# A graph layer with expert routing on one core: 40 edge groups in 16 steps instead of 20, four expert tiles after the last routing, and an earlier place for some loads and scatters

### Which function is being tuned?

```python
xn = layernorm(x)                                   # x: 3125 x 256, f32
# relational graph part: 50000 edges sorted by dst, 8 relations, block-diagonal weights
msg = xn[src] * edge_weight[:, None]
agg = segment_sum(msg, edge_type * N + dst)         # per relation
gnn = einsum('rnbi,rbio->nbo', agg, W_rel)
# linear attention over all 3125 tokens, layer norm, gelu MLP 256-256-256, layer norm
mix = layer_norm(mlp(x1) + x1)                      # x1 = layer_norm(attention(xn) + xn)
x = x + gnn + mix
# mixture of experts: 8 experts, top 2, 256-1024-256
f = layernorm(x)
top_w, top_i = top_k(f @ Wg + bg, 2)
out = x + sum_e w[:, e] * (gelu(f @ W1[e] + b1[e]) @ W2[e] + b2[e])
```

### What was edited?

The 40 groups are spread over 16 steps (two or three groups in each). Four more steps have no group; each engine runs them behind its part of the last dispatch. The scatters of dispatches 0 to 2 stand behind the gathers of groups 40, 49 and 55. Pool's adds are placed by the new steps, 13 of them ahead of the last gather in place of 16. The constants are loaded once the gathers of groups 0 and 1 have landed; the edge groups in the key stage stand two tiles later against the keys. The weights of the first two visits are issued in the last round once the plan is ready, and the wait for `mix_done` moves from the end of `mix_out` into the next group's first add.

```diff
+EDGE_STEPS = 16
+POST = 4
-STEPS = (NG - EARLY) // BLK
+STEPS = EDGE_STEPS + POST
...
+def first_group(n):
+    return EARLY + (NG - EARLY) * n // EDGE_STEPS
...
 def sent_group(d):
-    return EARLY + BLK * 5 + 1 + LEAD if r is None else KG + RB * (r + 3) + 1 + 4
+    return first_group(6) - 1 + LEAD if r is None else KG + RB * (r + 3) + 1 + 2
...
# sync engine
+            for s in range(CONSTS_BEHIND):
+                sp.wait_ge(gathered[s], 16 * GT)
             sp.dma_start(vecs[:, :, :], a["vecs"][:, 0:4, :]).then_inc(const_loaded, 16)
...
+            load_step(EDGE_STEPS + 1)
             sp.wait_ge(counts_ready, 3)
             for e in range(X):
...
+                if e == X // 2 - 1:
+                    load_step(EDGE_STEPS + 2)
+            for n in range(EDGE_STEPS + 3, STEPS):
+                load_step(n)
+            load_tile(PAD_ROW, STEPS, 0)
...
# Pool
-                n, r = divmod(q - EARLY - LEAD, BLK)
-                if n >= 0 and r == BLK - 1:
-                    add(n)
-            for n in range((NG - EARLY - LEAD) // BLK, STEPS - 1):
-                add(n)
+                for n in range(EDGE_STEPS - 1):
+                    if q == min(first_group(n) + LEAD + 1, NG - 1):
+                        add(n)
...
             pool.sem_inc(all_sent, 1)
-            add(STEPS - 1)
+            for n in range(EDGE_STEPS - 1, STEPS):
+                add(n)
...
# ScalarE, in the last round
+                if i == ROUNDS + 1:
+                    act.wait_ge(plan_ready, 1)
+                    early_weights(0)
+                    early_weights(1)
...
# PE and DVE, key stage
-                if t % 2 == 0:
-                    group(t // 2)
+                if t >= KEYS_AHEAD and t % 2 == 0:
+                    group((t - KEYS_AHEAD) // 2)
...
# PE, steps (DVE and ScalarE alike)
+                groups = range(first_group(n), first_group(n + 1)) if n < EDGE_STEPS else ()
                 up(n, w1, 0)
-                group(q)
+                for q in groups[:1]:
+                    group(q)
...
                 turn(n + 1, 0)
-                group(q + 1)
+                for q in groups[1:]:
+                    group(q)
...
                 down(n, w2, 0)
...
             pe.wait_ge(total_made, 1)
             total(turn_bank)
+            for n in range(EDGE_STEPS, STEPS):
+                step(n)
...
# DVE
-                dve.wait_ge(mix_done, tiles_mixed(i))
...
+                    edges(KG + RB * (i + 1), mixed=tiles_mixed(i - 2) if i >= 2 else 0)
...
+            for n in range(EDGE_STEPS, STEPS):
+                step(n)
+            early_result(STEPS - 1, visited[VISITS - 1])
...
             dve.wait_ge(counts_ready, 3)
+            dve.wait_ge(added[0], 16 * (STEPS - 1))
             turned(0, 1)
```

More of the change, by code:

```diff
@@ L40 @@
 CONSTS = 15
+CONSTS_BEHIND = 2
+KEYS_AHEAD = 2
 LAST_ROWS = 64
@@ L407, in _, with load_step @@
             sp.wait_ge(plan_ready, 1)
-            for n in range(STEPS):
+            def load_step(n):
                 load_tile(sp.value_load(steprow[0:1, n // VT, n % VT:n % VT + 1], min_val=0, max_val=PAD_ROW), n, 0)
+            for n in range(EDGE_STEPS + 1):
+                load_step(n)
                 if n == 1:
                     store_group(LAST_D)
-            load_tile(PAD_ROW, STEPS, 0)
             cnt = sp.alloc_register("sp_count")
@@ L428, in _ @@
                 sp.dma_start(slot_dram[bass.ds(n + e * CAP, P), :], padrows[:, :]).then_inc(pads_sent, 16)
+                if e == X // 2 - 1:
+                    load_step(EDGE_STEPS + 2)
+            for n in range(EDGE_STEPS + 3, STEPS):
+                load_step(n)
+            load_tile(PAD_ROW, STEPS, 0)
+            sp.wait_ge(tile_turned[0], STEPS + 1 + ONE)
+            sp.wait_ge(meta_ready[0], STEPS + 1 + ONE)
             sp.wait_ge(pads_sent, 16 * X)
@@ L688, in _, with early_weights @@
             act.wait_ge(const_loaded, 16 * CONSTS)
+            e_reg = act.alloc_register("act_expert")
+            def early_weights(v):
+                act.load(e_reg, visite[0:1, v:v + 1])
+                load_weights(act.snap(e_reg, min_val=0, max_val=X - 1), v % 2)
             for i in range(ROUNDS + 2):
                 stage = [i - r if r is not None else None for _, r in DISPATCH]
+                if i == ROUNDS + 1:
+                    act.wait_ge(plan_ready, 1)
+                    early_weights(0)
+                    early_weights(1)
                 for d in range(LAST_D):
@@ L715, in _ @@
                         turned(d, 2)
[L716 to L723, removed]
             act.activation(table_use[:, :], eps[:, :], ACT.Gelu)
@@ L736, in gelus, with step @@
                        .then_inc(act_ready[seg], 1)
-            for n in range(STEPS):
+            visited = {}
+            def step(n):
                 v = n // VT
@@ L741, in _ @@
                     act.load(e_reg, visite[0:1, v:v + 1])
-                    e = act.snap(e_reg, min_val=0, max_val=X - 1)
-                gelus(e, n, 0)
+                    visited[v] = act.snap(e_reg, min_val=0, max_val=X - 1)
+                gelus(visited[v], n, 0)
                 if n == 1:
@@ L759, in _ @@
                         load_weights((v + 2 - VISITS) % 2, v % 2)
+            for n in range(EDGE_STEPS):
+                step(n)
             act.load(cnt, latei[0:1, 0:1])
@@ L773, in expert @@
                     act.reg_add(k, k, 1)
-            act.activation(table_use[:, :], eps[:, :], ACT.Gelu)
+            for n in range(EDGE_STEPS, STEPS):
+                step(n)
             act.reg_mov(k, 0)
@@ L975, in _ @@
             last.then_inc(g_turned, 1)
+            group(KG - 1)
             pe.wait_ge(b2c_ready, 1)
@@ L1079, in _ @@
                     pe.wait_ge(weights_loaded[v % 2], 32 * (v // 2 + 1))
-                q = EARLY + BLK * n
+                groups = range(first_group(n), first_group(n + 1)) if n < EDGE_STEPS else ()
                 up(n, w1, 0)
-                group(q)
+                for q in groups[:1]:
+                    group(q)
                 if n == 2:
@@ L1199, in add_pair, with edges @@
                 dve.tensor_tensor(row, row, banks[:, bass.ds((p + 1) % 2, 1), 0:C], ALU.add).then_inc(pair_added, 1)
-            def edges(q, stored=0):
+            def edges(q, stored=0, mixed=0):
                 if q % BLK == 0:
@@ L1220, in edges @@
                         dve.wait_ge(out_stored, 16 * stored)
+                        alone(dve)
+                    if mixed:
+                        dve.wait_ge(mix_done, mixed)
                         alone(dve)
@@ L1470, in _ @@
             for t in range(NT):
-                if t % 2 == 0:
-                    edges(t // 2)
+                if t >= KEYS_AHEAD and t % 2 == 0:
+                    edges((t - KEYS_AHEAD) // 2)
                 if t + 1 < NT:
@@ L1480, in _ @@
             last.then_inc(gs_ready, 1)
+            edges(KG - 1)
             dve.wait_ge(b2_made, 1)
@@ L1522, in _ @@
                 if i + 1 < ROUNDS + 2:
-                    edges(KG + RB * (i + 1))
+                    edges(KG + RB * (i + 1), mixed=tiles_mixed(i - 2) if i >= 2 else 0)
                 for d, (g, _) in enumerate(DISPATCH):
@@ L1564, in _ @@
             ch_m = Chain(dve, dve_m)
+            dve.wait_ge(mix_done, NT)
             dve.wait_ge(plan_ready, 1)
@@ L1568, in _, with step @@
             e_regs = (e_reg, dve.alloc_register("dve_expert_odd"))
-            e = None
-            for n in range(STEPS):
+            visited = {}
+            def step(n):
                 v = n // VT
@@ L1573, in _ @@
                     dve.load(e_regs[v % 2], visite[0:1, v:v + 1])
[L1574 to L1578, removed]
+                    visited[v] = dve.snap(e_regs[v % 2], min_val=0, max_val=X - 1)
+                groups = range(first_group(n), first_group(n + 1)) if n < EDGE_STEPS else ()
+                for q in groups[:1]:
+                    edges(q, EARLY_D if n == 0 else 0)
                 if n:
-                    early_result(n - 1, last_e)
+                    early_result(n - 1, visited[(n - 1) // VT])
                 dve.wait_ge(meta_ready[0], n + (1 + ONE))
-                weight_chosen(ch_m, e, n % 2)
-                edges(q + 1)
+                weight_chosen(ch_m, visited[v], n % 2)
+                for q in groups[1:]:
+                    edges(q)
                 turned(n + 1, 0)
@@ L1589, in _ @@
                     place_early(chosen[LAST_D], LAST_D, DISPATCH[LAST_D][0], turn_bank)
+            window(LAST_D, DISPATCH[LAST_D][0])
+            for n in range(EDGE_STEPS):
+                step(n)
             add_pair(dve.snap(pair, min_val=0, max_val=NG * NT))
@@ L1624, in _ @@
                 place_rows(ch, d, b, mask, JUNK + EARLY_D * 2 * LG * P)
-            early_result(STEPS - 1, e)
-            assert ch_m.n == STEPS * M_STEPS
             alone(dve)
@@ L1638, in _ @@
```

(4 more changed lines are left out.)

### What did one profiled run look like?

The page is one execution under the profiler, slowest core; times in us unless marked ns, Lnnn a source line. Parts: engine busy times, 40 slices in busy tenths (PEclk is TensorE's granted clock), DMA queues, the critical chain, the costliest instruction groups (busy, mean ns, idle before and its releaser), DMA issues.

```text
span 1065.5 us, 19234 instructions
## 1 busy us (share of the span) xinstructions
PE 880.8 (83%) x5024; PEld 754.5 (71%) x5025; DVE 523.9 (49%) x1878; ACT 322.4 (30%) x744; POOL 557.4 (52%) x585
## 2 busy tenths in 40 slices
PE   4885799897788676864999999999619999999995
PEld 2443677676667565753888888888519989899994
DVE  4663344587778786874545444344312222222221
ACT  2443122143335233330222222222204333333432
POOL 4453777577555177577777777776141121212211
PEclk9999899999899898887899999999759999999998
DMA  8889433233322133237466666675331452524221
GB/s 293 348 336 324 139 106 106 82 105 104 104 70 75 41 110 119 68 106 264 138 190 184 199 188 207 220 218 180 114 107 31 114 168 60 165 62 114 35 40 21
DMA packets 57435, 150.58 MB, mean 141 GB/s; under 512 B 11463, under 2 KB 34519, under 8 KB 49368
## 3 DMA queue, kind: packets, MB, share of 16 engines
q0 software_dynamic: 29072, 65.35, 23.4%
q1 hardware_dynamic: 22336, 44.64, 11.7%
q10 hardware_dynamic: 5960, 39.80, 10.0%
HBM read 105.60 MB, written 44.15 MB: 141 GB/s over the span
## 4 chain that ended last, share of the span: by engine, by line
PE 61%; DVE 18%; issue 7%; DMA 5%; DVEq 3%; POOL 2%; ACTq 2%; ACT 2%; SPq 1%; POOLq 0%
PE banks L1052 17%; PE banks L1044 16%; PE banks L849 14%; PE banks L811 4%; DVE oh L1217 3%; PE banks L872 2%; DVE scratch L1303 2%; DVE scratch L1277 2%; PE banks L801 1%; DMA ln2b<-in_vecs 1%; PE banks L1031 1%; DVE acc L1199 1%; DMA ys<-expert_rows 1%; PE banks L865 1%; DVE scratch L1312 1%
## 5 line engine op out<-in xcount | busy, mean ns | idle before, releaser
L517 POOL DMA_INDIRECT ys<-rel_messages,idx x392 | 378.0, 964 | 154.1 <-issue 125.7
L849 PE MATMUL banks<-ys,oh 128*128 128x256 f32 x976 | 248.3, 404 | 61.4 <-DVE oh L1217 60.3
L734 ACT ACTIVATE ys<-banks,eb1T 128x128 f32<-128x128 f32 x432 | 155.2, 367 | 360.4 <-PE banks L1044 335.6
L849 PEld LDWEIGHTS banks<-ys,oh 128*128 128x128 f32 x976 | 188.2, 201 | 104.5 <-issue 80.2
L1217 DVE TENSOR_SCALAR oh<-iota,dstf,ew 128x128 f32 x488 | 143.5, 361 | 88.7 <-issue 36.8
L565 POOL DMA_INDIRECT out<-scratch,toki x34 | 52.6, 1548 | 210.0 <-DVEq L1666 195.6
L1044 PE MATMUL banks<-ys,xnT 128*128 128x128 f32 x896 | 111.0, 283 | 7.7 <-ACT ys L734 6.3
L1044 PEld LDWEIGHTS banks<-ys,xnT 128*128 128x128 f32 x896 | 108.1, 198 | 10.8 <-ACT ys L734 7.7
L1044 PE MATMUL banks<-ys,xn 128*128 128x128 f32 x832 | 100.0, 277 | 6.3 <-ACT ys L734 6.3
L1044 PEld LDWEIGHTS banks<-ys,xn 128*128 128x128 f32 x832 | 96.9, 192 | 8.7 <-ACT ys L734 7.8
L1052 PE MATMUL banks<-xnT,ys 128*128 128x256 f32 x448 | 101.3, 379 | 0.0
(11 more groups left out here) (202 smaller groups left out, 920.9 us busy)
## 6 DMA issues: line engine op xcount, KB each, us to landing
rel_messages<-ys SPq DMA_DIRECT2D x24, 1024.0 KB, 4.5
xnT<-in_ew ACTq DMA_DIRECT2D x18, 1024.0 KB, 6.6
xn<-in_ew ACTq DMA_DIRECT2D x18, 1024.0 KB, 7.0
ys<-expert_rows SPq DMA_DIRECT2D x56, 132.0 KB, 3.0
ys<-rel_messages,idx POOLq DMA_INDIRECT x392
out<-acc SPq DMA_DIRECT2D x5, 640.0 KB, 3.8
acc<-in_x SPq DMA_DIRECT2D x1, 1280.0 KB, 15.3
expert_rows<-padrows SPq DMA_DIRECT2D x9, 132.0 KB, 1.7
```

What stands on the lines that cost most here:

```text
L517: pool.indirect_dma_start(out=ring[:, q % SL, j, :], out_offset=None, in_=y_dram[:, :], in_offset=bass.IndirectOffsetOnAxis(ap=idx[:, c:c ...
L734: act.activation(h[:, m, :], up_banks[m % UB][:, m // UB * P:m // UB * P + P], ACT.Gelu, bias=eb1T[:, bass.ds(e, 1), m:m + 1].rearrange("p ...
L849: mm = pe.matmul(banks[:, bass.ds(p % 2, 1), 0:C], oh[:, k % 2, j, :], ring[:, slot, j, :] if isinstance(slot, int) else ring[:, bass.ds(s ...
```

### How fast was the old version?

| | before |
|---|---|
| median of 3 runs | 1070.8 us (1068.11 to 1071.4) |
| profiled execution: time, span | 1067.29 us, 1065.5 us |
| busy: PE, DVE, ACT, POOL | 880.8, 523.9, 322.4, 557.4 us |
| PE, expert up, L1044, 1728 matmuls, and down, L1052, 864 matmuls | 211.0 and 195.4 us |
| Pool, edge gathers, L517, 392 of them | 378.0 us, 964 ns each |
| Pool, dispatch scatters, L497, 40 of them | 40.5 us, 1011 ns each |
| Pool, adds of early tiles, L507, 20 of them | 32.1 us, 1606 ns each |
| PE busy from 600 to 740 us, and from 740 to 800 us | 134.5 us, 28.4 us |

### What was predicted before the run?

The prediction took Pool to bind the edge steps as much as PE. Its terms, +3 us at the last sum and +17 us behind it, summed to 20 us, shaded to 15: 1086 us, range 1066 to 1099.

### Did it help?

Slower: a run takes 1.4% more time than it did.

| | before | after |
|---|---|---|
| median | 1069.45 us (1067.84 to 1071.4) | 1082.61 us (1080.52 to 1089.94) |
| ratio, 95% interval | | 1.0138 (1.0092 to 1.0185) |
| profiled execution: time, span | 1067.29, 1065.5 us | 1089.94, 1088.2 us |

The change made the kernel slower by 13.2 us in the medians. The profiled execution is the longest of the four, 22.7 us of span above that of before, so its stretches sum to 22.7 and not to 13.2.

What follows compares the result with a forecast made beforehand.

Steps and rivals of the forecast that it cites:

- Pool stands still with too few groups in hand: At the slots of dispatches 0 and 1: scatters two groups sooner cost DVE about 10 us, then 8 us, waiting for gathers.
- Group 58 starts 10 us later: Start of the edge steps: with the stalls and the early gain, Pool's first gather of group 58 comes about 10 us later.
- 10 us of gathers behind dispatch 2: Behind dispatch 2: two gathered groups fewer are owed, so group 58 starts some 10 us later against the slots.
- The early gain of about 11 us: Early part: group 0's 8 us wait beside the constants and some 3 us from the moved wait return about 11 us.
- Pool's stretch loses only three adds: Gathers of groups 58 to 97: Pool's 246.6 us stretch loses only three adds, about 6 us.
- Pool binds just as much before.: Edge steps of the kernel before: Pool never rests for 246.6 us, so it binds as much as PE.
- Four tiles and four adds behind the last sum, 17 us more: Last edge sum to first late tile: four tiles and four adds make 44.3 us about 61 us, 17 more.
- The late tiles cost the same: After the first late tile: late tiles stay the same in number, no extra time forecast.
- The strongest other way: Nobody starves, PE sets the steps, edges end some 30 us sooner, about 1058 us; chance of faster 0.16.
- an overlap of stalls: Whole kernel: the 20 us sum was shaded to 15, as a stall may overlap with waits already there.

Runs made afterwards that it cites:

- the layout alone: The kernel before with only the 16 steps of 2.5 groups and the four tiles behind the last dispatch: 1080.56 us, ratio 1.0102.

### Why the direction and most terms were right, and which step missed

The main cause of the measured slowdown is that two parts of the change lose more than the third gains. Placing the scatters of three dispatches two groups sooner costs 22.3 us: with that alone put back the kernel took 1060.31 us in place of 1082.61. Four tiles behind the last dispatch, with 40 groups in 16 steps, cost 10.7 us: done alone they took the kernel from 1069.89 us (the kernel before, measured beside it) to 1080.56 us. The later constants, the key stage two tiles ahead, the earlier first weights and the moved wait gain 19.2 us: alone they gave 1050.72 us.

- **Pool stands still with too few groups in hand.** The prediction said that DVE would starve by about 10 us behind dispatch 0 and by 8 us behind dispatch 1, as group 50 would only be there near 457 us. The trace after shows waits of 10.75 and 8.84 us on the gathers of groups 41 and 50, the latter over at 454.33 us. In the kernel before Pool also waited there (27.95 and 9.12 us), but with two groups more in hand, and DVE lived from them through the 12.8 us of scatters. Pool's idle time had looked like room; it cost nothing only as long as the ring was full enough.
- **Group 58 starts 10 us later.** It started 11.9 us later in the trace. The terms that the prediction names, 10 and 8 us of stalls, 10 us of gathers behind dispatch 2 and 11 us of early gain, make 17 and not 10; it does not say what takes away the rest. Along Pool the trace has 12.1 us of gain at dispatch 0, then +9.6, +4.3 and +10.1 us. The stall behind dispatch 1 reached Pool by 4.3 us only, as a wait of 3.7 us for the slots of dispatch 2, which it met too soon. The cost of the earlier scatters alone is 22.3 us in medians (29.9 us in the two traces, of which 3.9 stood there ahead of the first moved scatter).
- **The early gain of about 11 us.** It was 12.1 us at dispatch 0 in the changed kernel, 14.4 us at the same place and 16.2 us at group 58 where it stood without the scatters and the new steps, and 19.2 us in medians. This term was sized too small, by 5 to 8 us.
- **Pool's stretch loses only three adds.** 246.6 us became 240.8, as forecast (6).
- **"Pool binds just as much before."** This is the step that failed. With 13 adds left out (25 us of Pool's time) the kernel before took 1069.18 us, a ratio of 1.0007, and its last edge sum stayed at 752.40 us. PE was the bound, busy for 134.5 of the 140 us from 600 to 740. The rows that told it were there: the last gather ended at 739.3 us and the last sum stood at 752.10, 12.8 us later, where in the changed kernel, which uses it at once, it is 5.3. So with the new steps the edges took 13.3 us less from group 58's first gather to the last sum, where 7 were forecast, and the last sum came 1.5 us sooner where the prediction had 3 us later. After the change the claim is right: the same 13 adds left out gave 23.3 us.
- **Four tiles and four adds behind the last sum, 17 us more.** It was 20.8 us, and 20.9 with the layout alone; five adds stand there. The extra lies at least in part in an add whose landing Pool waited 7.40 us for, beside 2 MB of weights issued 1.0 us after the add began; DVE held the next result for it, PE stood still for 4.0 us, and its next `down` took 6.40 us in place of 3.62. The granted clock was 0.50 from 799 to 804 us, the lower of its two levels (1.2 and 2.4 GHz); the rows below show the two `down`s. Issuing those weights later cleared that add and delayed two later ones, with no gain in the median (1083.33 us).
- **The late tiles cost the same.** They took 3.4 us more: the load of the second late tile landed late beside the next 2 MB of weights, PE waited 2.97 us for it, and `down` again ran partly at the lower clock (5.11 us). In the kernel that issues the late weights elsewhere the second load starts 8.7 us ahead of the first late tile in place of 1.9 us, that wait is gone, and the late tiles took 269.6 us in place of 272.5 (269.1 before). This term was missing.

Timeline of PE after, the `down` of the third of the four tiles, that of the fourth, and the first late one:

```profile
800.01 6.40 PE L1078 MATMUL banks<-xn,ys 128*128 128x256 f32 x16 [4.01 <-DVEq L1592]
810.04 3.62 PE L1078 MATMUL banks<-xn,ys 128*128 128x256 f32 x16
...
822.49 0.67 PE L1057 MATMUL banks<-ident,ys 128*128 128x128 f32 x2 [2.97 <-DMA ys<-expert_rows]
...
822.96 5.11 PE L1078 MATMUL banks<-xnT,ys 128*128 128x256 f32 x16
```

The strongest other way that was named was that nothing starves, PE sets the steps, the edges end some 30 us sooner and the time is about 1058 us. With the scatters put back the numbers were close to that, for another reason: nothing starved in the rounds, the last edge sum came 31.4 us sooner than before (720.71 for 752.10) and the time was 1060.31 us, but by the trace Pool and not PE still set the steps; DVE waited there for gathers (up to 10.38 us), and the last sum stood 6.2 us behind the start of the last gather.

That the forecast of 1086 us lies so near to the 1082.61 us measured is in part luck. Its sum was +20, and the trace has +22.7, but by misses that cancel: -4.5 us at the last sum, +3.8 us between it and the late tiles, +3.4 us behind. The layout alone was forecast at +10 (-7 and +17) and measured at +10.6, made of -13.6, +20.9 and +3.3. By the medians the sum was 7 us too high (+13.2), and it was shaded to 15 for an overlap of stalls; the trace shows about 4 us of that, less than the 7 that its +10 had already left out. Three of the four executions took 1080.52 to 1084.07 us. What made the profiled one longer is open; in the kernel that only issues the late weights elsewhere, dispatch 0's first scatter stood 2.9 us and group 58's first gather 4.5 us sooner (500.12 for 504.60 us).

### What carries over to other kernels?

An engine that waits at a fixed place of its program is safe only by what it has prepared for the others before that place. Before moving such a wait, compare the work in hand there with the time until the engine gets back to preparing, here 12.8 us of scatters and a group's 5 us.

Where two engines both hardly rest, look at how soon a product is used: here 12.8 us from the end of the last gather to the last sum where Pool was not the bound, 5.3 us where it was. The distance is a hint, and leaving out a piece of one engine's work is the test. Filling a hole with work taken from a busy stretch pays only if the engine it leaves is the bound there and stays so: an estimated 30 us of PE's work (four tiles at 7.5 us, from 406.4 us of up and down in 54 tiles) left the steps and the edge sums came 13.6 us sooner, while 20.9 us were added behind them.

### What did the runs show of the hardware?

- Pool's wait for the landing of an indirect add of 128 rows was about 3 us when no weights were loaded beside it (2.87, 2.89 and 2.78 us), and 6.3 to 8.1 us beside a 2 MB load on a hardware queue (7.40, 7.43 and 8.10 us in three kernels, 6.70 and 6.28 us in the one that issues the weights later). The Trainium skill, "DMA: Bandwidth & Descriptors", section "SWDGE vs HWDGE vs iDMA", says that software and hardware transfers feed different queues inside a DMA engine, which takes them in turn. The traces show no sign of an early turn for the small one: in the changed kernel DMA moved 377 GB/s from 798 to 799 us and nothing in the us behind it, and DVE went on with the landed add at 798.79 us, as the load ended. No run here shows the queues themselves.
- Pool's issue rate hardly depended on what moved: in the kernel before a gather took 0.95 us in the median, and 0.30 us lay between two, both from 445 to 479 us at 104 GB/s and from 640 to 720 us at 216 GB/s. 160 gathers with 13 adds and ten scatters took 240.8 us in the changed kernel and with the scatters put back, and 242.2 us with the layout alone.
- PE stood still from 796.0 to 800.0 us, the granted clock fell to 0.50 (1.2 GHz) near 799 us and was back at 1.00 from 806 us on, and the work right behind the pause took 1.8 times as long (6.40 for 3.62 us).
